# Second attention of a small vision tower: the seventeenth token's eviction, the gap clearing, and the place of a one-hot matrix

### What is the reference?

```python
dist = softmax(mean(x @ Wr + br, axis=1))
_, idx = top_k(dist, 4); idx = sort(idx)
Q, K, V = (proj(W, b) for W, b in ((Wq, bq), (Wk, bk), (Wv, bv)))   # 16 heads of 64
Qs, Ks, Vs = (gather(t) for t in (Q, K, V))                        # the 4 chosen heads of each image
score = softmax(Qs @ Ks.T / sqrt(64))
return (score @ Vs).reshape(b, s, 256) @ Wo + bo
```

### Which lines change?

The seventeenth fill is evicted into two neighbouring places, 16 and 17, of each row, both with the token's value (the source is read twice with a step of 0); the value in place 17 meets a zero wherever it would count. GpSimd's clearing of place 17 is dropped, and the counts of its semaphore are halved. The four steps of the second one-hot matrix are put between VectorE's first evictions of the first 17 fills, rather than behind all of them.

```diff
             if len(ks) > 1:
-                return (free(xg_of(u)[:, 0, first:], (2 * PU * QROW, len(ks)), (QROW, PU * units)),
-                        free(bank(fill_bank(at)), (PU * units, len(ks)), (1, PU * units)))
+                return (free(xg_of(u)[:, 0, first:], (2 * PU * QROW, len(ks)), (QROW, PU * units), (1, 2)),
+                        free(bank(fill_bank(at)), (PU * units, len(ks)), (1, PU * units), (0, 2)))
...
             def clear_gaps(u):
-                pool.memset(free(xg_even[:, 0, PU * QROW * u + NTOK:], (2 * PU * QROW, 2 * KT), (QROW, PU), (1, 1)),
-                            0.0).then_inc(xg_clear, 1)
...
             def clear_odd_gaps(k):
-                pool.memset(free(xg_odd[:, k, NTOK:], (QROW, 4 * PU), (1, 1)), 0.0).then_inc(xg_clear, 1)
...
-                    pool.wait_ge(xg_clear, 4)
+                    pool.wait_ge(xg_clear, 2)
...
-            def one_hot(lo, hi):
+            def one_hot(lo, hi, between=()):
                 for s in range(NSLOT):
+                    for at in between[s:s + 1]:
+                        fill_out(at)
...
-            for at in range(NFILL):
-                if not ON_ACT[at]:
-                    fill_out(at)
+            first_fills = [at for at in range(NFILL) if not ON_ACT[at]]
+            one_hot(2 * PU, 4 * PU, first_fills)
+            for at in first_fills[NSLOT:]:
+                fill_out(at)
             dve.tensor_tensor(free(sl, *by_slot), free(sl, *by_slot), free(chosen, (0, NSLOT), (1, NE)),
                               ALU.mult).then_inc(slots_ready, 1)
-            one_hot(2 * PU, 4 * PU)
...
-                    pe.wait_ge(xg_clear, (2, 4, 8)[v])
+                    pe.wait_ge(xg_clear, (1, 2, 4)[v])
```

### What did one profiled run look like?

The page is one execution under the profiler, slowest core; times in us unless marked ns, Lnnn a source line. Parts: engine busy times, 40 slices in busy tenths (PEclk is TensorE's granted clock), DMA queues, the critical chain, the costliest instruction groups (busy, mean ns, idle before and its releaser), DMA issues.

```text
span 355.5 us, 15346 instructions
## 1 busy us (share of the span) xinstructions
PE 297.3 (84%) x6506; PEld 243.5 (68%) x6506; DVE 244.8 (69%) x526; ACT 191.5 (54%) x409; POOL 156.6 (44%) x200
## 2 busy tenths in 40 slices
PE   0999999997589989868995559999898996875886
PEld 0898585843367767657873449899798996863475
DVE  2356446478868998975884676689877885772375
ACT  1012334466545866723875337888868884650430
POOL 4648000002634565420552433867767676783200
PEclk9999999999976978986997569999999998997899
DMA  6999740001034441000000495998988988713614
GB/s 195 368 421 378 180 184 0 0 1 55 26 130 156 160 163 67 33 4 2 1 0 2 133 302 171 297 284 256 290 265 265 314 274 260 223 29 63 245 61 193
DMA packets 48173, 57.32 MB, mean 161 GB/s; under 512 B 17628, under 2 KB 44924, under 8 KB 47612
## 3 DMA queue, kind: packets, MB, share of 16 engines
q1 hardware_dynamic: 41652, 52.94, 44.8%
q10 hardware_dynamic: 5896, 1.48, 1.9%
q0 software_dynamic: 576, 2.23, 1.8%
HBM read 45.04 MB, written 7.81 MB: 149 GB/s over the span
## 4 chain that ended last, share of the span: by engine, by line
PE 50%; SPq 15%; DVE 13%; issue 11%; DMA 6%; ACT 3%; POOL 2%; POOLq 0%; DVEq 0%
SPq L560 14%; PE ps L1480 12%; PE ps L1503 6%; PE ps L1658 6%; PE ps L1867 3%; PE ps L1610 3%; PE ps L1707 3%; PE ps L1581 3%; PE ps L1734 3%; PE ps L1559 2%; PE ps L1515 2%; DVE mx L1135 2%; DMA r<-in_x 2%; PE ps L1750 2%; DMA r<-pair_rows,idx 2%
## 5 line engine op out<-in xcount | busy, mean ns | idle before, releaser
L1480 PE MATMUL ps<-r 128*128 128x256 f32 x192 | 45.6, 394 | 8.7 <-DMA r<-in_x 8.7
L1480 PEld LDWEIGHTS ps<-r 128*128 128x128 f32 x192 | 37.5, 199 | 15.7 <-issue 10.6
L919 ACT ACTIVATE r<-ps 128x448 f16<-128x448 f32 x55 | 34.8, 659 | 20.2 <-PE ps L1707 19.5
L628 POOL TENSOR_TENSOR r<-r,own_head 128x544 f32<-128x544 f32 x16 | 18.3, 1148 | 54.0 <-DVE r L1072 52.8
L723 POOL TENSOR_TENSOR r<-r,quad 128x476 f16<-128x476 f16 x38 | 37.4, 1004 | 0.6
L1734 PE MATMUL ps<-r,ring 128*128 128x68 f16 x840 | 32.7, 201 | 5.5 <-DMA ring<-wsplit 4.1
L1734 PEld LDWEIGHTS ps<-r,ring 128*128 128x128 f16 x840 | 31.6, 101 | 8.0 <-DMA ring<-wsplit 4.3
L1707 PE MATMUL ps<-pairs_of,r 128*128 128x112 f16 x340 | 27.4, 228 | 8.4 <-DVE pairs_of L1299 6.1
L635 POOL TENSOR_TENSOR r<-r,rinv 128x544 f32<-128x544 f32 x16 | 18.3, 1141 | 32.9 <-DVE rinv L1161 32.9
L1610 PE MATMUL ps<-r 17*32 17x34 f32 x2048 | 25.5, 209 | 8.2 <-DVE r L1152 3.8
L1610 PEld LDWEIGHTS ps<-r 17*32 17x32 f32 x2048 | 22.1, 111 | 12.5 <-issue 11.9
(11 more groups left out here) (174 smaller groups left out, 689.8 us busy)
## 6 DMA issues: line engine op xcount, KB each, us to landing
ring<-wsplit SPq DMA_DIRECT2D x140, 192.0 KB, 3.3
r<-in_x SPq DMA_DIRECT2D x3, 1536.0 KB, 16.0
r<-in_w SPq DMA_DIRECT2D x4, 768.0 KB, 6.8
wsplit<-ring SPq DMA_DIRECT2D x16, 192.0 KB, 2.2
r<-r SPq DMA_DIRECT2D x14, 136.0 KB, 2.0
r<-r SPq DMA_DIRECT2D x14, 128.0 KB, 2.1
r<-in_x SPq DMA_DIRECT2D x4, 384.0 KB, 8.6
h<-in_pos SPq DMA_DIRECT2D x1, 1536.0 KB, 12.2
```

Source lines behind the costliest of these rows:

```text
L919: nc.scalar.activation(dst, src, ACT.Copy).then_inc(fill_act, 1)
L1480: mm = pe.matmul(bank((n - 1) % 2, 0, D), xT[:, c, k, i * P:(i + 1) * P], tokw[:, k, :], start=k == 0, stop=k == PKT - 1)
```

### How fast was the old version?

| what | value |
|---|---|
| median of three runs | 357.42 us (355.97 to 359.46) |
| span of the profiled execution | 355.5 us |
| its TensorE matmuls, busy | 297.3 us (84% of the span) |
| VectorE, ScalarE, GpSimd, busy | 244.8, 191.5, 156.6 us |
| the chain that ended last, share by engine | PE 50%, SPq 15%, DVE 13%, issue 11%, DMA 6%, ACT 3%, POOL 2% |
| mean granted clock of TensorE | 0.917 of full speed |
| weight loads of the second attention | 140 of 192 KB, issued from 198.9 us on |

### Faster or slower?

New time over old: 0.9909, so faster.

The ratio of the changed kernel to the kernel before is 0.9909, with a 95% interval of 0.9879 to 0.9938: 0.9% faster, or 357.37 x 0.0091 = 3.3 us, from 22 executions of each. The medians of all 22, 356.26 and 357.37 us, lie closer, because the ratio leaves out the executions that were more than 1.5% above the fastest of their kernel, 12 of the changed kernel and 2 of the kernel before. In a later set of runs the changed kernel had a ratio of 0.986 (0.9811 to 0.9908): its four executions took 352.02 to 354.44 us, against a median of 356.86 us over 19 executions of the kernel before.

The account below looks back on a forecast made before the run. TensorE at the start, then the head-weight stream, were taken to alternate as the bound to about 300 us; 2.7 us from waits plus 1 us from clock gave 357.4 - 3.7 = 353.7 us, between 351.8 and 356.2.

Parts of the forecast that it names:

- TensorE's gain at the start lets the stream restart earlier, and the end follows: Second attention: TensorE's gain before about 216 us restarts the weight stream earlier; nearly all 3.7 us reach the end.
- The forecast of 3.7 us: Whole kernel: 2.7 us from shorter TensorE waits plus about 1 us from the clock, 357.4 to 353.7 us.
- a gain of over 1%: Whole kernel: outcome faster by over 1%, chance 0.52, against 0.44 for within 1% and 0.04 for slower.
- The paired eviction takes 1.1 us: Seventeenth eviction, start of second attention: 896 elements take 1.1 us, estimated from ordinary evictions, instead of 2.18 us.
- The rival: Seventeenth eviction: each of 896 elements still costs 4.9 ns, so 4.4 us; time about 359 us; no chance of its own.
- 2.7 us gained by shorter waits, and 1 us by the clock: Second attention's start: TensorE waits about 0.6 us instead of 3.51; the clock stays high, 42 query matmuls about 1 us sooner.
- The matrix is made in the idle time between earlier evictions: Second one-hot matrix, made in idle time between evictions, so the next tokens' first fill, about 0.56 us, runs at once.
- the queue's 4.5 us for a limit: Weight queue after the first 21 loads: its 4.5 us wait for TensorE caps the gain; 3.7 us lies under it.
- count for nothing more: Dropped GpSimd clearings and four later ScalarE evictions, about 1 us each, lie beside the stream and add no gain.

### Why was the prediction right, and where steps missed?

**The main cause.** The second attention loads 140 blocks of weights into 21 slots, and after 21 loads the queue had to wait for TensorE's first value stage: 5.1 us of waits, the longest 4.5. TensorE came late because it stood 3.51 us for the second one-hot matrix and ran the stage behind that wait at half clock. With the matrix made earlier, the queue waits 0, all loads are issued in 99.7 us instead of 106.2, and the end follows: ratio 0.9909 (0.9879 to 0.9938), 3.3 us. With only the place of the matrix changed, the queue's wait was gone too, and the ratio was 0.9833 (0.9772 to 0.9894). With the whole change in place but the first reload held back by one value stage, the queue waited 2.9 us and the ratio was 0.9971 (0.9927 to 1.0015), against 0.986 (0.9811 to 0.9908) for the unheld change on the same chip. So it is the earlier restart of the stream that pays, and TensorE's earlier start by itself pays little.

**TensorE's gain at the start lets the stream restart earlier, and the end follows.** Right, as above. The forecast of 3.7 us lies inside the measured 2.2 to 4.3 us (0.62 to 1.21% of 357.37). That interval lies on both sides of 1%, so a gain of over 1%, the likeliest of the outcomes forecast (0.52), is not shown.

**The paired eviction takes 1.1 us.** Right: 1.09 us for 896 elements, against 2.18 us for the 448 lone ones. The working does not give this number: half of the 1.33 us for two ordinary evictions is 0.67 us for 448 elements, and 896 at that price would be 1.33 us. The rival, that each two-byte element keeps its price of 4.9 ns, would have been 4.4 us.

**2.7 us gained by shorter waits, and 1 us by the clock.** The sum of 3.7 us came near by errors that go against each other. TensorE's waits of 3.51 and 0.26 us became 0.40 and 0.98 us, which is 2.4 us gained instead of 2.7. The last of them was put at 0.6 us, as if the 0.56 us of the fill that runs meanwhile lay wholly under the eviction of 1.1 us; only 0.25 us of it did (the fill ended at 204.95 + 3.16 = 208.11 us, the eviction began at 207.86), and TensorE went on 0.15 us after the eviction's end. The clock gave more than the 1 us: the 42 matmuls of the first query stage did take 1.53 us at full clock instead of 2.58 at half (1.05 us), but other matmuls behind the wait sped up too (8 matmuls of a fill took 0.55 us instead of 0.93). In all, the first value stage began 211.56 - 199.96 = 11.6 us after the first load instead of 214.90 - 198.91 = 16.0. That is 4.4 us, of which 2.0 us lie outside the waits, and 3.3 us reached the end by the ratio.

The granted clock fell to 0.50, its lower level of 1.2 GHz, in TensorE's wait of 3.51 us and stood there until about 214.3 us. After waits of 0.98 us, and of 2.06 us with the placement alone, it stayed at full speed, 2.4 GHz. With the paired eviction alone, behind a wait of 2.61 us, the query stage took 2.40 us, at a granted clock of 0.56 in 210.2 to 212.5 us.

**The matrix is made in the idle time between earlier evictions.** This step missed in part. The first of its four instructions, a tensor_scalar of 112 columns that takes 0.21 to 0.27 us when GpSimd is idle, took 1.34 us: it started 0.23 us behind a GpSimd memset of 1.50 us and ended just after it (204.24 against 204.17 us). The eviction behind it came late, and TensorE waited 0.40 us for it, a wait that the prediction did not have. The Trainium skill, "SBUF — State Buffer", section "Who interferes with whom", says that a tensor_scalar that uses VectorE's two ports and a GpSimd instruction exclude each other, the second one waiting until the first ends. The trace agrees: 1.34 us in a tensor_scalar, and 0.33 us in a scalar_tensor_tensor beside the same memset; that the ports are the reason is not shown by a row. It cost nothing that can be seen: with that other form the wait of 0.40 us was gone and the first value stage began 0.6 us sooner, and the ratio was 0.9891 (0.9828 to 0.9954), no better than with the tensor_scalar. The queue waited for nothing in either.

**The parts.** The prediction's sum took both parts for needed and the queue's 4.5 us for a limit that the 3.7 us stay under. The runs show that the place of the matrix does it alone: ratio 0.9833 (0.9772 to 0.9894) with the old evictions and all clearings, and no wait of the queue. The paired eviction and the dropped clearing alone gave 0.9951 (0.9891 to 1.0011), with 3.1 us of the queue's wait left, and nothing that can be seen on top of the placement. That ScalarE's four shorter evictions (0.94 us each instead of up to 2.16) and GpSimd's fewer clearings "count for nothing more" agrees with that. That the queue's wait is the limit of the gain was not tested.

**Left open.** The size of the gain is less sure than its cause: the medians of all 22 executions of each kernel differ by 1.1 us, the ratio gives 3.3 us, and in the later set the medians of all executions, 352.87 and 356.86 us, differ by 4.0 us. In the compared traces a late value stage ran slower in the changed kernel (2.43 us against 1.60), in a stretch (295.3 to 302.0 us) with a granted clock of 0.55, behind TensorE's longest wait for weights, 3.0 us. It is not there in every execution: in another trace of the changed kernel value stages took at most 1.76 us (280.82 to 282.58). In the same traces the first 24 matmuls of the last projection took 4.13 us instead of 2.79, at a granted clock of 0.66 instead of 1.00. Both give back part of the gain in this one execution; why the clock fell there was not tried.

### What carries over to other kernels?

Where a load queue runs through a ring of buffers, look for its own wait: here the engine that frees the first slots held up the whole stream once, at its start, and 4.4 us there were worth about 3.3 us at the end. When several parts of a change attack one such wait, try each alone, because the first may use the wait up and the others then show nothing. When work is moved into another engine's gaps, look at what the other engines run in them: here a tensor_scalar of 0.21 us took 1.34 us beside a memset.

### What did the runs show of the hardware?

- Lone two-byte writes 64 bytes apart were dear on three engines: 2.18 us for 448 on VectorE (4.9 ns each), up to 2.16 us for 448 on ScalarE, and 1.07 us, a rough span, for 224 on GpSimd. Written as pairs of neighbours, 896 elements took 1.09 us on VectorE and 0.94 us on ScalarE.
- A VectorE tensor_scalar lasted until a GpSimd memset that had begun before it ended (1.34 us instead of 0.21), while a scalar_tensor_tensor with two operands in SBUF took 0.33 us beside the same memset, and evictions from PSUM kept their 0.62 us.
